# Eight-core perceiver block: x turned on the chip, a query-key group in other banks, the first attention steps in another order, zero products in TensorE's waits

## The chip, the cores and the metric

The kernel runs on all 8 cores of one Trainium2 chip. Each core works on its own 4 of 32 batch entries and exchanges nothing with the others. The metric is the device time in microseconds of the slowest core, as the median of several runs.

## The reference

One block of a perceiver: cross attention of 32 latent rows onto 257 context rows, a selective scan, and a small MLP with +1/-1 weights, each behind a layer norm and with a residual.

```python
x = x + xattn(_layernorm(x), ctx, ctx, Wq, bq, Wk, bk, Wv, bv, Wo, bo)   # x (32, 32, 256), ctx (32, 257, 256)
x = x + scan(_layernorm(x), W_x, W_dt, b_dt, A_log, D, W_out, b_out)
x = x + ffn(_layernorm(x), k0, k1, k2, s0, s1, s2)

def xattn(query, key, value, ...):          # 16 heads of 64
    q, k, v = query @ Wq + bq, key @ Wk + bk, value @ Wv + bv
    probs = softmax(q @ k.T / sqrt(64))
    return (probs @ v) @ Wo + bo
```

## The kernel before

A core has 4 x 32 = 128 rows of x, which is one tile of 128 partitions by 256 channels. The program is written by hand for each engine: SyncE issues all loads in one order (`loads`, line 283), TensorE multiplies, VectorE (DVE) and ScalarE (ACT) move and correct results, GpSimd (POOL) splits the context. Each engine runs its list strictly in order, and semaphores in `sig` tie the lists together. So the order of work is the order in which the lines stand in each engine's block.

The start runs as follows. SyncE loads `rows` first: x, x turned (`xT`, made on the host), the last context key and small columns, then the weights wq, wkT and the context, in pieces. TensorE runs `WARM[0]` = 7 products of a tile of zeros (`keep_awake`, line 407), which write bank 0 and are used by nobody. DVE takes mean and variance of x (`statistics`, line 921). TensorE turns the mean so that it lies along the free axis (line 417), DVE subtracts it from `xT` (line 930); ACT makes 1/sqrt(var) with Ln and Exp (`inverse_deviation`, lines 722 and 725), TensorE turns that (line 420), DVE multiplies (line 933). Between the turns stand 1 and 2 more zero products.

Then the attention. `queries` (lines 395 and 396) multiplies wq with the normed x in three calls, in banks 4, 5, 4; DVE adds the bias (line 954, `qT`). The keys are never formed: `query_keys(g)` (line 446) multiplies q with Wk for a group g of four heads (four groups, two banks each by `QK_BANK`). Each of the 8 banks is split into a high part, a cast by ACT (`query_keys_high`, line 736), and a low part, a subtraction by DVE (`query_keys_low`, line 960). The signals `qk_hi` and `qk_lo` count them. `scores(u)` is, for unit u (one of 4 batch entries, one of two halves of the heads), two times six products (line 403, high and low parts with the context's). It writes banks 0 and 1 or 2 and 3. DVE takes the maxima (line 967), ACT the exponentials (line 744), DVE normalises (line 977). `turn_probs(u)` (lines 486 and 490) turns the probabilities into banks 4 and 5 (the last key's into 5 or 7), ACT and DVE split them into `pT_hi` (line 757) and `pT_lo` (line 985), ACT copies the last key's (`last_probabilities`, line 764), and `weighted_context(u)` (line 403 again) multiplies them with the context into bank 6. TensorE's order is:

```python
queries(0, 0, 2); queries(1, 2, 2); query_keys(0); query_keys(1); queries(2, 4, 4)
scores(0); query_keys(2); scores(1); query_keys(3); turn_probs(0)
for s in range(2, UNITS):
    scores(s); weighted_context(s - 2); turn_probs(s - 1)
```

Values, the output projection, the scan and the MLP follow. The change touches none of them. GpSimd splits each piece of turned context into `ctxT_hi` and `ctxT_lo` (lines 318 and 312) as it lands; scores wait for it.

Of the kernel before, what the change touches and what calls it, by code (L numbers as in the profile page):

```python
# [22 lines left out]
P = 128  # L23
# [17 lines left out]
CH = NS // NCH  # L41
WARM = [7, 1, 2, 3]
EPS = 1e-5
# [5 lines left out]

ROWS = {"x": D, "xT": D, "last": TB * DC, **COLS}  # L50

# [6 lines left out]
ctxT_hi ctxT_lo ctx_hi ctx_lo  # L58
stats1_ready var1_ready ln1_ready rstd1_ready mean1_turned rstd1_turned xc1T_ready x1T_ready q_summed bq_ready q_ready qk_summed qk_hi qk_lo
scores_ready max_ready exp_done inv_ready probs_ready p_turned last_turned pT_hi pT_lo last_ready z_summed zT_ready  # L60
# [31 lines left out]
def perceiver_block(nc, ins, out):  # L92
    with ExitStack() as stack:
# [23 lines left out]
        x_in, last_key = cols["x"], cols["last"]  # L117
        xT = cols["xT"].rearrange("p (c n) -> p c n", c=DC)
        ident_sb = sb("ident", [P, P])
# [36 lines left out]
        rstd = sb("rstd", [P, 3])  # L156
        xb = sb("xb", [P, D])
        xn1T = sb("xn1T", [P, DC, P])
        (qk_hi,), in_qk_hi = region("query_keys_hi", DC * H * P, [("qk_hi", [P, DC, H // HG, TB, P], F32R)])
# [59 lines left out]
        Q_BANK = [4, 5, 4]  # L219
        QK_BANK = [6, 7, 2, 3, 6, 7, 6, 7]  # L220
        VALUES_BANK = [0, 1, 4]
# [59 lines left out]
        @block.sync  # L281
        def _(sync):
            loads = [(rows_all[:], "rows"), (wq[:, 0], "wq0"), (wq[:, 1], "wq1"), (wkT[:, 0:2], "wk0"),
                     (wkT[:, 2:4], "wk1"), (ctxT_raw[:, 0], "ctxT0"), (wq[:, 2:4], "wq2"), (ctxT_raw[:, 1], "ctxT1"),
                     (wkT[:, 4:], "wk2"), (ctxT_raw[:, 2], "ctxT2"), (ctx_raw[:, 0], "ctx0"),
                     (ctxT_raw[:, 3], "ctxT3")] + [(ctx_raw[:, b], f"ctx{b}") for b in range(1, TB)]
            loads += [(wv[:], "wv"), (wo[:], "wo"), (masks_all[:], "tri"), (wxT[:], "wxT"), (wdt[:], "wdt"),
                      (wout[:], "wout"), (k1[:], "k1"), (k0[:], "k0"), (k2[:], "k2")]
            for dst, src in loads:
                sync.dma_start(dst, ins[src]).then_inc(sig[f"{src}_in"], 16)  # L290
            for dst, src in ((bo, "bo"), (bdt, "bdt"), (dskip, "dskip"), (bout, "bout")):
                sync.dma_start(dst[:], ins[src].partition_broadcast(P)).then_inc(sig[f"{src}_in"], 16)
            sync.wait_ge(sig["ctxT_lo"], TB)
            sync.wait_ge(sig["ctx_lo"], TB)
            sync.dma_start(a_rows[:].rearrange("p i c n d -> p (i c n d)"), ins["a_rows"].partition_broadcast(P)) \
                .then_inc(sig["a_rows_in"], 16)
            sync.wait_ge(sig["y_out_ready"], 1)
            sync.dma_start(out, y_out[:]).then_inc(sig["stored"], 16)
            sync.wait_ge(sig["stored"], 16)
# [92 lines left out]
        def _(pe):  # L392
# [21 lines left out]

            pe.wait_ge(sig["ident_set"], 1)
            pe.wait_ge(sig["var1_ready"], 1)
            pe.transpose(bank(7, P), mv[:, 0, 0:1].to_broadcast([P, P]), ident).then_inc(sig["mean1_turned"], 1)
            keep_awake(WARM[1], 0)
            pe.wait_ge(sig["rstd1_ready"], 1)
            pe.transpose(bank(6, P), rstd[:, 0:1].to_broadcast([P, P]), ident).then_inc(sig["rstd1_turned"], 1)  # L420
            keep_awake(WARM[2], 0)
            pe.wait_ge(sig["x1T_ready"], 1)
# [11 lines left out]
            def query_keys(g):  # L434
                if g < 3:
                    pe.wait_ge(sig[f"wk{g}_in"], 16)
                pe.wait_ge(sig["q_ready"], min(g, 2) + 1)
                if g == 1:
                    pe.wait_ge(sig["qk_hi"], 1)
                if g >= 2:  # L440
                    queries_left(2 + 4 * (g - 2))
                for j in range(2):
                    for c in range(DC):
                        for e in range(2):
                            rows = slice(e * E, (e + 1) * E)
                            last = pe.matmul(query_keys_in_bank(g, e)[:, c, :, j, :],  # L446
                                             wkT[rows, 2 * g + j, c * P:(c + 1) * P],
                                             qT[rows, 2 * g + j, :].rearrange("p (b q) -> p b q", b=TB),
                                             start=True, stop=True)
                            if j == 1 and c == DC - 1:  # L450
                                last.then_inc(sig["qk_summed"], 1)

            def queries_left(banks):
                pe.wait_ge(sig["qk_lo"], banks)

            def scores(u):
                b, half = unit(u)
# [6 lines left out]
                if u >= 2:  # L464
                    pe.wait_ge(sig["probs_ready"], u - 1)
                for gi in range(2):
                    g = 2 * half + gi
                    if u == 0:
# [3 lines left out]
                                     [lambda k: ctxT_hi[:, b, k, :], lambda k: ctxT_lo[:, b, k, :]])  # L472
                last.then_inc(sig["scores_ready"], 1)

            def turn_probs(u):

                pe.wait_ge(sig["probs_ready"], u + 1)
                if u == 1:
                    queries_left(PAIRS)
                if u >= 1:  # L480
# [56 lines left out]
            query_keys(0)  # L537
            query_keys(1)
            queries(2, 4, 4)
            scores(0)  # L540
            query_keys(2)
# [43 lines left out]
            two(bank(5, 2 * NS), lambda k: rx1T[:, k, :], lambda k: wx_bc[:, k, :]).then_inc(sig["bc_summed"], 1)  # L585
            keep_awake(WARM[3], 1)

# [128 lines left out]
        def _(act):  # L716
            act.preload_act_table_set("natural_log_exp_and_others")

            def inverse_deviation(i):
# [6 lines left out]
                    .then_inc(sig[f"rstd{i + 1}_ready"], 1)  # L726

            act.wait_ge(sig["eps_set"], 1)
            inverse_deviation(0)
# [54 lines left out]
            query_keys_high(7)  # L784
            for s in range(1, UNITS):
                exponentials(s, 0)
                probs_high(s - 1)
                if s == 1:
                    last_probabilities(0)
                exponentials(s, 1)  # L790
# [127 lines left out]
        def _(dve):  # L918
# [8 lines left out]
            dve.wait_ge(sig["rows_in"], 16)  # L927
            statistics(0, x_in)
            dve.wait_ge(sig["mean1_turned"], 1)
            dve.tensor_tensor(xn1T[:], xT, spread(bank(7, P), 1, DC), ALU.subtract).then_inc(sig["xc1T_ready"], 1)  # L930
            dve.wait_ge(sig["xc1T_ready"], 1)
# [93 lines left out]
            maxima(1)  # L1025
            query_keys_low(6)
            query_keys_low(7)
            probs_low(0)
            normalise(1)
# [140 lines left out]
def core_inputs(a, core):  # L1170
# [10 lines left out]
    x = a["x"][mine].reshape(P, D)  # L1181
    own = {"rows": np.concatenate([x, x.reshape(P, DC, P).transpose(2, 1, 0).reshape(P, D), last, cols], axis=1)}
    for b in range(TB):
# [23 lines left out]
```

## Time and profile before

| | |
|---|---|
| time before, median of 3 runs | 95.46 us (95.45 to 95.72) |
| the profiled execution's own time | 96.03 us |
| its span, slowest core (core 2) | 94.2 us |
| spans of the eight cores | 91.8 to 94.2 us |
| busy on core 2: PE, DVE, ACT, POOL | 85.3, 61.4, 59.4, 34.2 us |
| chain that ended last: PE, DMA, ACT, DVE | 65%, 9%, 9%, 8% |

A span runs from the first to the last instruction of a core; the time of the execution has some 1.8 us around it. Engines are named PE (products), PEld (weight loads), DVE, ACT, POOL and SP. In a timeline each row gives start, duration, engine, line, operation, what is written from what, and in brackets how long the engine idled in front of it and what ended that. Rows merge several instructions where "x2" or "x16" says so. The granted clock is the share of full speed at which TensorE was allowed to run.

### The profile page before, as it was taken

Reading aid. Unit: us, or ns where it says so; the run is one execution under the profiler, and the core shown is the slowest. Engines: PE = TensorE matmul, PEld = TensorE weight load, DVE = VectorE, ACT = ScalarE, POOL = GpSimd, SP = SyncE. Lnnn points to the kernel's source line nnn. Section 1 sums busy time; section 2 is a strip of 40 time slices with the busy share of each in tenths; the row PEclk is TensorE's granted clock in tenths of the full one; section 3 lists DMA queues with packets and bytes.
Section 4 is the critical chain, followed back from the end, with each engine's and each line's share of the span. In section 5 each row is a group of like instructions: output and inputs, shape, how many; then the busy total and the mean of one; then the engine's idle time right before and its main releaser. Section 6 shows DMA issues by size and latency. Waiting matters only on the chain.

```text
span 94.2 us, 1780 instructions; the slowest of 8 cores (91.8 to 94.2 us)
## 1 busy us (share of the span) xinstructions
PE 85.3 (91%) x644; PEld 73.7 (78%) x645; DVE 61.4 (65%) x145; ACT 59.4 (63%) x141; POOL 34.2 (36%) x37
## 2 busy tenths in 40 slices
PE   4899589989699999999999999978999999999980
PEld 1258489879599999999989786644798987989970
DVE  1265552288987977977865474786998921885650
ACT  5020620188695688988999995669999712836530
POOL 3000849109615399900000008899994000000000
PEclk9999966999999999999999999999999999999999
DMA  1979999999999856993000000000000000000001
GB/s 19 254 247 298 312 277 318 342 355 325 276 343 314 177 40 114 252 332 136 0 0 0 0 0 0 0 7 0 0 0 0 0 0 0 0 7 0 0 0 56
DMA packets 4231, 11.31 MB, mean 120 GB/s; under 512 B 480, under 2 KB 1408, under 8 KB 3712
## 3 DMA queue, kind: packets, MB, share of 16 engines
q1 hardware_dynamic: 4224, 11.21, 41.1%
q8 instruction: 5, 0.08, 0.3%
q14 instruction: 2, 0.02, 0.0%
HBM read 11.08 MB, written 0.13 MB: 119 GB/s over the span
## 4 chain that ended last, share of the span: by engine, by line
PE 65%; DMA 9%; ACT 9%; DVE 8%; issue 3%; SPq 3%; DVEq 0%; ACTq 0%
PE ps L403 21%; DMA wq<-in_wq 9%; PE ps L617 8%; PE ps L684 7%; PE ps L626 4%; PE ps L531 4%; PE ps L395 3%; PE ps L396 3%; SPq L290 3%; PE ps L486 3%; PE ps L446 2%; PE ps L711 2%; ACT qk_hi L736 2%; ACT pT_hi L757 2%; ACT w L768 1%
## 5 line engine op out<-in xcount | busy, mean ns | idle before, releaser
L736 ACT CAST qk_hi<-ps 128x512 fp32r<-128x512 f32 x8 | 4.3, 589 | 11.8 <-PE ps L446 11.8
L995 DVE SCALAR_TENSOR_TENSOR zT<-last_probs,rows,ps 128x256 f32<-128x256 f32 x16 | 7.0, 477 | 4.4 <-PE ps L403 4.4
L744 ACT ACTIVATE ps<-ps,neg_max 128x257 f32<-128x257 f32 x16 | 7.4, 465 | 3.3 <-DVE neg_max L967 3.3
L312 POOL TENSOR_TENSOR ctx_lo<-ctx_raw,ctx_hi 128x512 fp32r<-128x512 f32 x4 | 5.1, 1282 | 9.4 <-ACT ctx_hi L774 9.4
L684 PE MATMUL ps<-h,w 128*128 128x256 f32 x64 | 8.2, 284 | 0.1
L617 PE MATMUL ps<-driven,tri_b 128*128 128x256 f32 x32 | 7.7, 384 | 0.5 <-DVE driven L1080 0.4
L684 PEld LDWEIGHTS ps<-h,w 128*128 128x128 f32 x64 | 7.8, 188 | 0.5 <-DVE h L1124 0.3
L357 POOL TENSOR_SCALAR w<-w_raw,sign 128x2048 fp32r<-128x2048 f32 x1 | 2.0, 1968 | 16.8 <-DVE w_raw L1013 16.8
L403 PE MATMUL ps<-pT_hi,ctx_hi 128*128 128x256 f32 x32 | 6.7, 289 | 1.0 <-DVE pT_lo L985 1.0
L617 PEld LDWEIGHTS ps<-driven,tri_b 128*128 128x128 f32 x32 | 5.8, 190 | 2.3 <-issue 1.7
L403 PE MATMUL ps<-ctxT_hi,qk_hi 128*128 128x258 f32 x32 | 7.4, 313 | 0.0
L960 DVE TENSOR_TENSOR qk_lo<-ps,qk_hi 128x512 fp32r<-128x512 f32 x8 | 5.2, 686 | 3.2 <-ACT qk_hi L736 3.2
L1088 DVE SCALAR_TENSOR_TENSOR terms<-ps,bc,inv 128x256 f32<-128x256 f32 x16 | 6.6, 476 | 0.3 <-ACT inv L876 0.3
L985 DVE TENSOR_TENSOR pT_lo<-ps,pT_hi 128x256 fp32r<-128x256 f32 x16 | 6.1, 417 | 1.1 <-ACT pT_hi L757 0.9
L403 PE MATMUL ps<-ctxT_lo,qk_hi 128*128 128x258 f32 x32 | 6.4, 283 | 0.0
L403 PE MATMUL ps<-pT_hi,ctx_lo 128*128 128x256 f32 x32 | 6.4, 282 | 0.0
L403 PE MATMUL ps<-ctxT_hi,qk_lo 128*128 128x258 f32 x32 | 6.4, 282 | 0.0
L403 PE MATMUL ps<-pT_lo,ctx_hi 128*128 128x256 f32 x32 | 6.4, 281 | 0.0
L768 ACT ACTIVATE w<-k,sign 128x1024 fp32r<-128x1024 uint8 x5 | 6.2, 1267 | 0.0
L410 PE MATMUL ps<-idle 128*128 128x512 bf16 x12 | 5.1, 553 | 1.2 <-DVE idle L919 1.2
L967 DVE TENSOR_REDUCE neg_max<-ps 128x2 f32<-128x514 f32 x8 | 5.5, 683 | 0.9 <-PE ps L403 0.9
L757 ACT CAST pT_hi<-ps 128x256 fp32r<-128x256 f32 x16 | 5.2, 380 | 1.3 <-PE ps L486 1.3
(153 smaller groups left out, 232.8 us busy)
## 6 DMA issues: line engine op xcount, KB each, us to landing
a_rows<-in_a_rows SPq DMA_DIRECT2D x1, 1536.0 KB, 11.7
ctxT_raw<-in_ctxT SPq DMA_DIRECT2D x4, 258.0 KB, 9.1
ctx_raw<-in_ctx SPq DMA_DIRECT2D x4, 256.0 KB, 10.4
wv<-in_wv SPq DMA_DIRECT2D x1, 1024.0 KB, 13.2
wo<-in_wo SPq DMA_DIRECT2D x1, 1024.0 KB, 16.1
k<-in_k SPq DMA_DIRECT2D x1, 1024.0 KB, 17.8
wq<-in_wq SPq DMA_DIRECT2D x2, 256.0 KB, 4.1
wkT<-in_wk SPq DMA_DIRECT2D x2, 256.0 KB, 6.0
```

Of the source, the lines that this page charges most:

```text
L403: last = pe.matmul(dst, lhs[i](k), rhs[j](k), start=(n == 0), stop=(n == 5))
L617: last = pe.matmul(bank(NUM_BANK[half % len(NUM_BANK)], D, j * D), tri_b[:, c * NCH + n, :], driven[c][:, :, n, :], start=True, stop=True)
L684: return pe.matmul(bank(H2_BANK[i], 2 * P, j * 2 * P), w1[:, c, f:f + P], parts(h1, c), start=first, stop=(c == FC - 1), skip_group_check= ...
L736: act.copy(query_keys_place(qk_hi, i // 2, i % 2), query_keys_in_bank(i // 2, i % 2).rearrange("p c b j q -> p c (b j) q")) \
L744: last = act.activation(exps, exps, ACT.Exp, bias=neg_max[:, u % PB, gi:gi + 1], accum_out=row_sum[:, u % PB, gi:gi + 1])
L757: act.copy(pT_hi[u % 2][:, k].rearrange("p g n -> p (g n)"), turned_place(u, k)) \
L768: act.activation(w1[:, c, :], k1[:, c, :], ACT.Identity, scale=sign1[:, 0:1], bias=sign1[:, 1:2]) \
L960: dve.tensor_tensor(query_keys_place(qk_lo, i // 2, i % 2), query_keys_in_bank(i // 2, i % 2).rearrange("p c b j q -> p c (b j) q"), query ...
L967: dve.tensor_reduce(neg_max[:, u % PB, :], ps[:, 2 * (u % 2):2 * (u % 2) + 2, 0:SK], AX.X, ALU.max, negate=True).then_inc(sig["max_ready"], 1)
L985: dve.tensor_tensor(pT_lo[u % 2][:, k].rearrange("p g n -> p (g n)"), turned_place(u, k), pT_hi[u % 2][:, k].rearrange("p g n -> p (g n)") ...
L995: last = dve.scalar_tensor_tensor(zT[:, c, half * H // 2:(half + 1) * H // 2, b * L:(b + 1) * L], last_probs[u % 2][:].rearrange("p (h q) ...
L1088: dve.scalar_tensor_tensor(terms[c][:, n, :].rearrange("p (c d) -> p c d", c=DC), bank(NUM_BANK[(2 * c + n // 2) % len(NUM_BANK)], D, (n % ...
```

## The change

- The load `rows` no longer carries `xT`. TensorE turns the two halves of x into bank 5, ACT copies them to a tile `xT`, and DVE's subtraction waits for the copy.
- `WARM` gets two more places: 5 zero products at the start instead of 7, 2 behind the turning of x, 1 and 2 as before, and 3 ahead of the wait for `qk_hi` in `query_keys(1)`. The last value, ahead of the scan, stays 3.
- The first context load goes ahead of the second wk load.
- Query-key group 2 is summed in banks 4 and 5 instead of 6 and 7. Its wait for `qk_lo` goes, group 3 waits for 2 instead of 6, and `turn_probs(0)` now waits for 6.
- The first six products of `scores(0)` stand ahead of the third call of `queries`.
- ACT's `probs_high(0)` and `last_probabilities(0)` stand ahead of the first exponential of unit 1. DVE's `probs_low(0)` stands ahead of `query_keys_low(7)`.

```diff
-WARM = [7, 1, 2, 3]
+WARM = [5, 2, 1, 2, 3, 3]
-ROWS = {"x": D, "xT": D, "last": TB * DC, **COLS}
+ROWS = {"x": D, "last": TB * DC, **COLS}
-        xT = cols["xT"].rearrange("p (c n) -> p c n", c=DC)
+        xT = sb("xT", [P, DC, P])
-        QK_BANK = [6, 7, 2, 3, 6, 7, 6, 7]
+        QK_BANK = [6, 7, 2, 3, 4, 5, 6, 7]
@@ sync
-                     (wkT[:, 2:4], "wk1"), (ctxT_raw[:, 0], "ctxT0"), (wq[:, 2:4], "wq2"), (ctxT_raw[:, 1], "ctxT1"),
+                     (ctxT_raw[:, 0], "ctxT0"), (wkT[:, 2:4], "wk1"), (wq[:, 2:4], "wq2"), (ctxT_raw[:, 1], "ctxT1"),
@@ tensor
             pe.wait_ge(sig["ident_set"], 1)
+            pe.wait_ge(sig["rows_in"], 16)
+            for c in range(DC):
+                last = pe.transpose(bank(5, P, c * P), x_in[:, c * P:(c + 1) * P], ident)
+            last.then_inc(sig["x_turned"], 1)
+            keep_awake(WARM[1], 0)
             pe.wait_ge(sig["var1_ready"], 1)
             pe.transpose(bank(7, P), mv[:, 0, 0:1].to_broadcast([P, P]), ident).then_inc(sig["mean1_turned"], 1)
-            keep_awake(WARM[1], 0)
+            keep_awake(WARM[2], 0)
             pe.wait_ge(sig["rstd1_ready"], 1)
             pe.transpose(bank(6, P), rstd[:, 0:1].to_broadcast([P, P]), ident).then_inc(sig["rstd1_turned"], 1)
-            keep_awake(WARM[2], 0)
+            keep_awake(WARM[3], 0)
...
                 if g == 1:
+                    keep_awake(WARM[5], 0)
                     pe.wait_ge(sig["qk_hi"], 1)
-                if g >= 2:
-                    queries_left(2 + 4 * (g - 2))
+                if g == 3:
+                    queries_left(2)
...
-            def scores(u):
+            def scores(u, groups=range(2)):
...
-                for gi in range(2):
+                for gi in groups:
...
-                last.then_inc(sig["scores_ready"], 1)
+                if gi == 1:
+                    last.then_inc(sig["scores_ready"], 1)
...
                 pe.wait_ge(sig["probs_ready"], u + 1)
-                if u == 1:
-                    queries_left(PAIRS)
+                if u <= 1:
+                    queries_left(6 + 2 * u)
...
             query_keys(1)
+            scores(0, [0])
             queries(2, 4, 4)
-            scores(0)
+            scores(0, [1])
@@ scalar
+            act.wait_ge(sig["x_turned"], 1)
+            act.copy(xT[:].rearrange("p c n -> p (c n)"), bank(5, D)).then_inc(sig["xT_ready"], 1)
             act.wait_ge(sig["eps_set"], 1)
             inverse_deviation(0)
...
             for s in range(1, UNITS):
+                if s == 1:
+                    probs_high(0)
+                    last_probabilities(0)
                 exponentials(s, 0)
-                probs_high(s - 1)
-                if s == 1:
-                    last_probabilities(0)
+                if s > 1:
+                    probs_high(s - 1)
@@ vector
             statistics(0, x_in)
+            dve.wait_ge(sig["xT_ready"], 1)
             dve.wait_ge(sig["mean1_turned"], 1)
...
             query_keys_low(6)
+            probs_low(0)
             query_keys_low(7)
-            probs_low(0)
```

## Rows read from the trace of the kernel before

**Rows 1.** Spans and mean granted clocks of four cores.

```profile
core 1: 94.0 us, clock 0.982
core 2: 94.2 us, clock 0.982
...
core 5: 91.8 us, clock 1.000
core 6: 93.2 us, clock 1.000
```

**Rows 2.** Timeline (start us, us, what), cores 5, 2, 6: first turned probabilities.

```profile
19.12 0.66 PE L486 MATMUL ps<-ident,probs 128*128 128x128 f32 x4
...
21.58 0.65 PE L486 MATMUL ps<-ident,probs 128*128 128x128 f32 x4
...
20.55 0.66 PE L486 MATMUL ps<-ident,probs 128*128 128x128 f32 x4
```

**Rows 3.** Timeline, core 5, from the queries to the first weighted context.

```profile
6.38 0.49 PE L395 MATMUL ps<-xn1T,wq 128*128 128x128 f32 x2 [0.16 <-DVE xn1T L933]
...
10.18 1.29 DVE L960 TENSOR_TENSOR qk_lo<-ps,qk_hi 128x512 fp32r<-128x512 f32 x2 [1.28 <-ACT qk_hi L736]
...
10.29 1.16 PE L446 MATMUL ps<-qT,wkT 64*128 64x128 f32 x16 [0.76 <-ACT qk_hi L736]
...
11.38 0.49 PE L395 MATMUL ps<-xn1T,wq 128*128 128x128 f32 x2
...
13.47 0.69 DVE L954 SCALAR_TENSOR_TENSOR qT<-ps,bq_scaled 128x512 f32<-128x512 f32 x1
...
14.79 1.16 PE L446 MATMUL ps<-qT,wkT 64*128 64x128 f32 x16
...
17.75 0.22 ACT L744 ACTIVATION_READ_ACCUMULATOR ps<-ps,neg_max 128x1 f32 x1
...
18.03 1.16 PE L446 MATMUL ps<-qT,wkT 64*128 64x128 f32 x16 [0.43 <-DVE qk_lo L960]
...
21.13 0.41 ACT L764 COPY last_probs<-ps 128x256 f32<-128x256 f32 x1
...
21.64 0.42 DVE L985 TENSOR_TENSOR pT_lo<-ps,pT_hi 128x256 fp32r<-128x256 f32 x1 [0.19 <-ACT last_probs L764]
...
22.21 0.47 PE L403 MATMUL ps<-pT_hi,ctx_hi 128*128 128x256 f32 x2 [0.78 <-DVE pT_lo L985]
```

**Rows 4.** Timeline, core 2, from the landing of x to the first queries.

```profile
3.86 0.43 DVE L923 BATCH_NORM_STATS2 stats<-rows 128x6 f32<-128x256 f32 x1 [2.73 <-DMA rows<-in_rows]
...
4.65 0.45 PE L417 MATMUL ps<-ident,mv 128*128 128x128 f32 x1 [0.29 <-DVE mv L925]
...
5.32 0.42 PE L420 MATMUL ps<-ident,rstd 128*128 128x128 f32 x1
...
6.33 0.49 PE L395 MATMUL ps<-xn1T,wq 128*128 128x128 f32 x2
```

**Rows 5.** Timeline of PE, core 2, around the wait for the third load of wq.

```profile
12.19 0.55 PE L395 MATMUL ps<-xn1T,wq 128*128 128x128 f32 x2 [0.80 <-DMA wq<-in_wq]
```

**Rows 6.** Windows: engines busy, granted clock, DMA; core 1, then core 2.

```profile
7.50:10.50 3.00, 3.00 (x16) 2.77 (x15) 1.00 (x6) 0.00 (x0) 0.41 (x1) 0.50 0.89 280
...
12.50:15.50 3.00, 3.00 (x17) 3.00 (x15) 0.80 (x2) 0.00 (x0) 2.43 (x3) 0.50 0.92 284
```

**Rows 7.** Timeline of PE, core 1: the turning of the late mean.

```profile
5.56 0.29 PE L417 MATMUL ps<-ident,mv 128*128 128x128 f32 x1 [1.30 <-DVE mv L925]
```

**Rows 8.** Timeline, core 6: two zero products, first queries.

```profile
6.22 1.06 PE L410 MATMUL ps<-idle 128*128 128x512 bf16 x2
7.08 0.73 PE L395 MATMUL ps<-xn1T,wq 128*128 128x128 f32 x2
```

**Rows 9.** DMA issues, core 2: first load (count, KB, us to landing).

```profile
rows<-in_rows SPq DMA_DIRECT2D x1, 285.5 KB, 3.1
```

**Rows 10.** Page of core 2, part 2: what DMA moved in 40 equal slices.

```profile
GB/s 19 254 247 298 312 277 318 342 355 325 276 343 314 177 40 114 252 332 136 0 0 0 0 0 0 0 7 0 0 0 0 0 0 0 0 7 0 0 0 56
```

More of the change, by code:

```diff
@@ L58 @@
 ctxT_hi ctxT_lo ctx_hi ctx_lo
-stats1_ready var1_ready ln1_ready rstd1_ready mean1_turned rstd1_turned xc1T_ready x1T_ready q_summed bq_ready q_ready qk_summed qk_hi qk_lo
+x_turned xT_ready stats1_ready var1_ready ln1_ready rstd1_ready mean1_turned rstd1_turned xc1T_ready x1T_ready q_summed bq_ready q_ready qk_summed qk_hi qk_lo
 scores_ready max_ready exp_done inv_ready probs_ready p_turned last_turned pT_hi pT_lo last_ready z_summed zT_ready
@@ L585, in _ @@
             two(bank(5, 2 * NS), lambda k: rx1T[:, k, :], lambda k: wx_bc[:, k, :]).then_inc(sig["bc_summed"], 1)
-            keep_awake(WARM[3], 1)
+            keep_awake(WARM[4], 1)
             pe.wait_ge(sig["tri_in"], 16)
@@ L928, in _ @@
             statistics(0, x_in)
+            dve.wait_ge(sig["xT_ready"], 1)
             dve.wait_ge(sig["mean1_turned"], 1)
-            dve.tensor_tensor(xn1T[:], xT, spread(bank(7, P), 1, DC), ALU.subtract).then_inc(sig["xc1T_ready"], 1)
+            dve.tensor_tensor(xn1T[:], xT[:], spread(bank(7, P), 1, DC), ALU.subtract).then_inc(sig["xc1T_ready"], 1)
             dve.wait_ge(sig["xc1T_ready"], 1)
@@ L1181, in core_inputs @@
     x = a["x"][mine].reshape(P, D)
-    own = {"rows": np.concatenate([x, x.reshape(P, DC, P).transpose(2, 1, 0).reshape(P, D), last, cols], axis=1)}
+    own = {"rows": np.concatenate([x, last, cols], axis=1)}
     for b in range(TB):
```

## The prediction

> **What bounds the kernel now.** I read the spans of the cores first. The device time is that of the slowest of eight cores, and they are far apart: core 5 needs 91.8 us, core 6 93.2, core 1 94.0, core 2 94.2 [rows 1]. The second view is the order of time on PE. The first turning of probabilities (line 486, called T0 here) starts at 19.12 us on core 5, 20.55 on core 6 and 21.58 on core 2 [rows 2]. From there to the end of the span it is 91.8 - 19.12 = 72.7, 72.7 and 72.6 us. So everything behind T0 is one rigid piece and the cores differ only by what happens in their first 21 us. The kernel's time is set by the worst start among eight.
>
> The third view says why starts differ. From the first queries to T0 core 5 takes 19.12 - 6.38 = 12.74 us [rows 2, 3], core 2 21.58 - 6.33 = 15.25 [rows 2, 4], which is 2.51 more. 0.80 of that is PE waiting for the third load of wq [rows 5]; the other 1.71 is the clock: the granted clock of core 2 is 0.50 (its 1.2 GHz level) from 12.5 to 15.5, and core 1 shows the same from 7.5 to 10.5 [rows 6]. What PE did before each fall: on core 2 it idled for the first group's cast (0.76 us on every core, as in [rows 3]) and then for wq; on core 1 it had idled 1.30 us for the late x [rows 7]. Core 6 has another form of it: two zero products there take 7.08 - 6.22 = 0.86 us, 0.43 each, and its first pair of query products lasts 0.73 instead of the 0.49 of core 5 [rows 3, 8].
>
> On an undisturbed core (5) two stalls are left in the reordered stretch: 0.43 us ahead of the last query-key group, until the low parts of the group before it have left banks 6 and 7, and 0.78 us ahead of the first weighted context (Z0), until the low part of the probabilities is there [rows 3].
>
> **The change, part by part.** All sums start from rows of core 5 and say what the other cores add.
>
> 1. *x without its turned copy in the load.* The first load shrinks from 285.5 KB [rows 9] by 128 KB to 157.5. It lands 3.1 us after its issue. If landing were all latency, nothing is gained; what there is at most is the transfer of 128 KB. Estimate: in the second and third slice, 2.4 to 7 us, the core's DMA moved 254 and 247 GB/s [rows 10], so 128 KB are 0.5 us. I take 0.3, bounds 0 and 0.5. Later loads move up as well.
>
> The Trainium skill, "DMA: Bandwidth & Descriptors", section "Latency and other measured facts", says that most of a transfer's fixed cost of about 2 us is the receipt round trip to HBM, whatever the size. By that rule alone the gain of this step would be the lower end, 0. The row of 3.1 us for 285.5 KB leaves room for both.
>
> 2. *x turned on the chip.* Added on PE: two turnings of x, on ACT one copy of 128x256, and DVE's first subtraction now waits for it. Before, with x landed at 3.86 (L), the mean is turned at L+0.79, the deviation at L+1.46, and the queries start at L+2.47 [rows 4]. A copy out of PSUM of that shape takes 0.41 [rows 3]. At full clock: x is turned at about L+0.4, the copy runs to L+0.9, and the logarithm waits for it, 0.2 later than now. The two zero products (0.22 each) end ahead of the mean's turn. So the chain is 0.2 us longer. At half clock PE itself is the chain: two turnings of some 0.24 each (estimate: one lasts 0.45 with its drain there, 2 x 0.24 are 0.48) and two zero products at 0.43 make L+1.38 before the mean can be turned, 0.6 later than now. With the 0.3 of step 1 the queries start 0.1 earlier (full clock) or 0.3 later (half clock). Bounds: 0.25 earlier, 0.6 later.
>
> 3. *Five head products instead of seven.* 7 x 0.43 end at about 4.3, 5 x 0.43 at about 3.4, so PE is idle from there to the landing of x: that hides the turnings, and costs nothing unless the clock then rises later (rival 2).
>
> 4. *Three zero products in the wait for the first cast.* 3 x 0.22 = 0.66 us into an idle stretch of 0.76 [rows 3]: nothing on the path at full clock. At half clock 3 x 0.43 = 1.3, 0.5 too long. What it should do is keep PE active ahead of the queries' third group.
>
> 5. *Context load ahead of wk1.* 256 KB forward, 256 KB back, 1.0 us at the same rate. wk1 is wanted at 10.29 and the clean start of its group shows that it has been there; the 128 KB saved return half. The wait for the third wq load, with the same bytes ahead of it less 128 KB and 0.75 us of scores in front, goes on all cores: 0.80 on core 2, 0 on core 5.
>
> 6. *First half of scores(0) ahead of the third queries.* It needs the low parts of group 0, which end at 10.18 + 1.29 = 11.47 [rows 3]; with about 0.14 of signalling PE starts at 11.61 instead of 11.38: +0.23. Six of twelve products take 0.75 us, then the queries run 12.36 to 14.14. DVE's bias step on them ended 14.16 - 11.38 = 2.78 after their start, so now at 15.14. In front of it only the other half of scores(0) is left as cover (to 14.9), so group 2 starts at 15.27 instead of 14.79: **+0.48**.
>
> 7. *Group 2 in banks 4 and 5.* Group 3 no longer waits for the low parts of group 2; it follows scores(1): 15.27 + 1.09 + 1.5 = 17.86, 0.17 earlier than 18.03, and the 0.43 stall is gone. But T0 gains nothing by that: the probabilities follow group 2's casts and then the exponentials (end 17.75 + 0.22 = 17.97, that is group 2 + 3.18), then normalising. So T0 = 15.27 + 4.33 = 19.60, +0.48, and PE idles 0.65 in front of it.
>
> 8. *Turned probabilities ahead of ACT's exponentials and DVE's last low part.* Group 3's casts on ACT end about 2.2 us after its first product (1.1 of products, two casts), now at 20.1, beside T0. ACT then does the two high parts and the last key (before: last key starts 21.13), which ends at about 21.03, as the exponential of 0.47 is behind it. DVE's second low part then runs 21.13 to 21.55 (before 21.64 to 22.06 [rows 3]), and Z0 can start at 21.70. PE comes from scores(2) at 19.60 + 0.63 + 1.46 = 21.69. So the 0.78 stall is gone and Z0 starts at 21.70 instead of 22.21: **-0.5**. What is late next: the exponentials of unit 1 and group 3's last low part are pushed back; the probabilities of unit 1 are ready at about 23.1 against 23.2 wanted, and the next low part about 0.15 us too late. I give back 0.15. Net of steps 6 to 8: **-0.35**.
>
> **The sum.** Undisturbed core: -0.35 - 0.1 = -0.45; half clock in its start: -0.35 + 0.3, about 0. Core 2: 94.2 - 2.5 - 0.4 = 91.3. Core 1: 94.0 - 1.5 (3 us at half clock) - 0.4 = 92.1. Core 6, whose first queries ran at half clock, stays: 93.2. The slowest is then between 92.1 and 93.2; I take the middle, 92.7. The profiled execution took 96.03 us, 1.83 more than its span of 94.2. 92.7 + 1.8 = **94.5 us**. The profiled execution lies 0.57 above the median of 95.46; by the same 1.83 the median's slowest span is 93.6, still 0.4 above core 6, so I take it that there too one core of eight had a fallen clock or a wait for wq. If not, see rival 1.
>
> **Rivals.**
> *1. The disturbed core is not cured.* The late x or another cause makes a clock fall somewhere anyway. For it: core 1 fell behind a late x, which the zero products of step 4 come too late for. Against: PE now has work right at the landing of x. Then only -0.35 of the order is left: 95.46 - 0.35 = 95.1, between 94.9 and 95.5.
> *2. Slower: the start stays at half clock.* With two head products less, PE idles earlier and longer where x is late, and the clock rises later. On a late core (undisturbed frame 91.8 - 6.38 + 7.0 = 92.4): +0.3 (step 2), queries 0 and 1 at half clock, 3.5 instead of 1.8 us, +1.7, step 4 too long by 0.5, order -0.35: 94.5 + 1.83 = 96.4. It is slower than 95.46 once more than half of those first queries run at half clock. For it: core 6 already shows this with seven products. Against: x lands earlier, and PE is then busy without a break.
> *3. The order gives nothing.* T0 moves by the 0.48 of step 6 and the exponentials pushed back hold Z1 by as much; with the disturbances as they are: 95.5.
>
> **How the numbers follow.** Forecast 66% (own range 93.8 to 95.0), rival 1 16%, rival 2 11%, rival 3 7%. The range goes from 93.7 (all cores at the 92.1 of core 1, less 0.2) to 95.6 (rivals 1 and 3), which leaves rival 2 and little else outside. 0.3% is about what a measurement of this kernel tells from no change. Faster: the forecast, half of rival 1, a little of 3: 0.76. Same: 0.13. Slower: 0.11.
>
> **What would show it.** Step 1 and 2: time from x's landing to the first queries 2.7 (full clock) instead of 2.2 to 2.5, landing 0.3 earlier. Step 5: no wait for wq on any core. Step 6: group 2 starts 0.5 later after group 1 than on core 5. Steps 7 and 8: no stall ahead of group 3 and Z0, about 0.65 ahead of T0, Z0 15.3 us after the first queries instead of 15.8. Clock: no window of 0.50 between 5 and 20 us on any core. Wrong if a core still shows one there, or if T0 to the end is no longer 72.7 less 0.8.

## The result and the profile after

The kernel after takes 94.11 us (median of 4 runs, 93.95 to 94.18); the kernel before took 95.59 beside it (95.45 to 95.73). The ratio is 0.984, with a 95% interval of 0.982 to 0.987: 1.6% faster. The prediction was 94.5 in a range of 93.7 to 95.6. Everywhere below, executions in which two or four cores were granted only about 0.83 of the clock and which took about 102 us or more are left out, and the ratios leave out those over 1.5% above their kernel's fastest as well.

The spans of the cores in the profiled execution (93.95 us) answer to [rows 1]:

```profile
core 0: 91.6 us, clock 1.000
core 1: 91.5 us, clock 1.000
core 2: 91.8 us, clock 1.000
core 3: 92.1 us, clock 1.000
core 4: 91.7 us, clock 1.000
core 5: 92.0 us, clock 1.000
core 6: 91.9 us, clock 1.000
core 7: 91.1 us, clock 1.000
```

All eight lie between 91.1 and 92.1; before they lay between 91.8 and 94.2. The page's line of granted clock and its chain that ended last:

```profile
PEclk9999999999999999999999999999999999999999
...
PE 79%; DVE 9%; ACT 5%; issue 2%; DVEq 0%
```

The clock is not below full in any slice (before, slices 6 and 7 of core 2 showed 0.6), and the chain holds no DMA any more. Before, the 9% of DMA in it was the third load of wq from issue to landing (8.62 us on core 2); PE itself idled 0.80 us for it [rows 5]. The timeline of core 1 (start, duration, engine, line, operation, idle in front and what ended it) is the counterpart of [rows 3, 4]:

```profile
3.69 0.43 DVE L935 BATCH_NORM_STATS2 stats<-rows 128x6 f32<-128x256 f32 x1 [2.56 <-DMA rows<-in_rows]
...
3.80 0.66 PE L418 MATMUL ps<-ident,rows 128*128 128x128 f32 x2 [0.30 <-DMA rows<-in_rows]
...
4.50 0.37 ACT L737 COPY xT<-ps 128x256 f32<-128x256 f32 x1 [2.48 <-PE ps L418]
...
6.26 0.49 PE L395 MATMUL ps<-xn1T,wq 128*128 128x128 f32 x2 [0.15 <-DVE xn1T L946]
...
9.34 0.82 PE L410 MATMUL ps<-idle 128*128 128x512 bf16 x3
...
10.09 1.16 PE L452 MATMUL ps<-qT,wkT 64*128 64x128 f32 x16
...
11.49 0.48 PE L403 MATMUL ps<-ctxT_hi,qk_hi 128*128 128x258 f32 x2 [0.24 <-DVE qk_lo L973]
...
12.29 0.38 PE L395 MATMUL ps<-xn1T,wq 128*128 128x128 f32 x2
...
14.27 0.69 DVE L967 SCALAR_TENSOR_TENSOR qT<-ps,bq_scaled 128x512 f32<-128x512 f32 x1 [1.08 <-PE ps L396]
...
15.11 1.16 PE L452 MATMUL ps<-qT,wkT 64*128 64x128 f32 x16 [0.16 <-DVE qT L967]
...
17.85 1.16 PE L452 MATMUL ps<-qT,wkT 64*128 64x128 f32 x16
...
19.25 0.66 PE L493 MATMUL ps<-ident,probs 128*128 128x128 f32 x4 [0.24 <-DVE probs L990]
...
21.05 0.42 DVE L998 TENSOR_TENSOR pT_lo<-ps,pT_hi 128x256 fp32r<-128x256 f32 x1 [0.20 <-ACT last_probs L774]
...
21.62 0.48 PE L403 MATMUL ps<-pT_hi,ctx_hi 128*128 128x256 f32 x2
```

The reader is to see five things. x is turned as soon as it has landed and copied 0.7 us later. The queries start 2.57 us after the landing (6.26 - 3.69). The three zero products fill the wait for the cast (9.34 to 10.09). The first half of scores(0) waits 0.24 us for low parts, and group 2 (15.11) waits for the bias step on q, which starts at 14.27. T0 (19.25) waits 0.24 us by the profile's count for the probabilities, and the weighted context (21.62) follows scores(2) without the 0.78 us of [rows 3]; a gap of about 0.2 us is left there, as it starts 0.15 us behind the end of the low part (21.05 + 0.42). From the first queries to T0 it is 12.99 us (12.74 on core 5 before), to the weighted context 15.36 (15.83 before). One thing did not change: the first queries start at 6.49 us on the average of the eight cores, and at 6.41 before, though x lands 0.5 us earlier (3.49 and 4.01).

### The profile page after: what moved, and what is told of

It reads as the page before. It is cut to its first block, busy times and chain, and to the rows that moved or that the text cites. A ratio compares the mean times of both kernels' runs of the same rounds, so it can differ in the third digit from the quotient of the medians.

```text
span 92.1 us, 1795 instructions; the slowest of 8 cores (91.1 to 92.1 us)
## 1 busy us (share of the span) xinstructions
PE 85.4 (93%) x650; PEld 73.5 (80%) x650; DVE 61.5 (67%) x145; ACT 59.7 (65%) x142; POOL 34.2 (37%) x37
## 4 chain that ended last, share of the span: by engine, by line
PE 79%; DVE 9%; ACT 5%; issue 2%; DVEq 0%
PE ps L403 23%; PE ps L625 8%; PE ps L692 7%; PE ps L395 5%; PE ps L410 5%; PE ps L396 4%; PE ps L493 4%; PE ps L634 4%; PE ps L538 4%; PE ps L452 3%; PE ps L719 2%; PE ps L497 2%; ACT qk_hi L746 2%; DVE qk_lo L973 1%; PE ps L567 1%
## 5 line engine op out<-in xcount | busy, mean ns | idle before, releaser
L410 PE MATMUL ps<-idle 128*128 128x512 bf16 x16 | 6.7, 537 | 1.2 <-DVE idle L931 1.2
L318 POOL CAST ctxT_hi<-ctxT_raw 128x516 fp32r<-128x516 f32 x4 | 2.5, 614 | 9.1 <-DMA ctxT_raw<-in_ctxT 9.1
```

The source lines that it names most:

```text
L410: pe.matmul(bank(b), idle[:, 0:P], idle[:], start=True, stop=True)
```

## The experiments

All of them are runs on eight cores, three rounds or more beside the kernel before. The time is a maximum over eight cores, so I also read the spans of all cores in all executions of a kernel. "Late cores" are those with a span of 92.8 us or more; "median core" is the median over all cores and executions.

| kernel | median us | median core | late cores |
|---|---|---|---|
| before (60 executions) | 95.67 | 92.4 | 159 of 480 |
| after | 94.11 | 91.7 | 0 of 32 |
| e1, no zero products at the cast | 94.16 | 91.5 | 2 of 32 |
| e2, these alone | 95.50 | 92.2 | 14 of 72 |
| e3, order alone | 95.28 | 92.1 | 19 of 80 |
| e4, x turned alone | 94.59 | 92.1 | 4 of 56 |
| e5, scores(0) whole again | 93.55 | 91.1 | 0 of 32 |
| e6, splits back | 94.52 | 92.2 | 0 of 32 |
| e7, no zero products behind the turning | 95.07 | 91.6 | 22 of 80 |
| e8, all but the x turning | 95.30 | 91.75 | 20 of 80 |
| e9, zero products at the landing, full load | 96.10 | 92.9 | 38 of 64 |

The kernel before did not do equally well beside all of them: beside e1 to e4 its median core was at 92.3 with 63 of 200 late, beside e5 to e8 at 92.2 with 32 of 152, beside e9 to e12 at 92.75 with 64 of 128. The ratio to the kernel before, from the comparison of each: e1 0.985 (0.977 to 0.993), e2 1.000 (0.995 to 1.005), e3 0.996 (0.991 to 1.001), e4 0.993 (0.988 to 0.998), e5 0.982 (0.977 to 0.987), e6 0.990 (0.987 to 0.993), e7 0.994 (0.991 to 0.997), e8 1.000 (0.997 to 1.003), e9 1.003 (1.000 to 1.007).

### e1: without the zero products in the cast's wait

```diff
-WARM = [5, 2, 1, 2, 3, 3]
+WARM = [5, 2, 1, 2, 3, 0]
```

> The kernel after, without the three zero products in the wait for the first cast. Theory A (the clock fell because two idle stretches lay close together, 0.76 us for the cast and 0.4 to 0.8 for the third load of wq, and the second is gone by the other order and the smaller load): same as after, 94.1 +- 0.15 us, no core with a granted clock under 0.99, PE idle 0.75 us ahead of group 1. Theory B (the zero products are what keeps the clock): some core falls to half clock as cores 1 and 2 did before, at least 1.5 us on it, slowest span 93 or more, 94.8 to 95.5 us.

Same as after, as theory A has it. The idle stretch is back (PE of core 0, the groups 0 and 1):

```profile
8.31 1.16 PE L452 MATMUL ps<-qT,wkT 64*128 64x128 f32 x16
10.23 1.16 PE L452 MATMUL ps<-qT,wkT 64*128 64x128 f32 x16 [0.76 <-ACT qk_hi L746]
```

and nothing falls for it in the profiled execution. One execution in four had a core at 93.7 with a recorded clock of 1.000 (95.68 us; the ratio of 0.985 is without it), so that these products never help is not shown. That they are not what brings the gain is shown together with e2.

### e2: the zero products alone

```diff
                 if g == 1:
+                    keep_awake(3, 0)
                     pe.wait_ge(sig["qk_hi"], 1)
```

> The kernel before, with only the three zero products ahead of the wait for the first cast. Theory A: the fall behind the wait for wq goes (core 2 before), the wait itself (0.4 to 0.8 us) and the fall on a core with late x (core 1 before) stay: 95.0 to 95.4 us. Theory B: all falls go, 94.4 to 94.8 us. A third reading, that the zero products only cost time: 95.6 or more.

No difference: the ratio is 1.000. Both named outcomes were lower than what came. Together with e1: this part of the change is worth nothing that these runs can show.

### e3: the order alone

The kernel before with steps 6 to 8 of the prediction and nothing else (`QK_BANK`, the half of `scores(0)`, the moved splits on ACT and DVE). The load order, step 5, is the old one.

> The kernel before, with only the new order (first half of scores(0) ahead of the third queries, group 2 in banks 4 and 5, the two moved splits): x turned still comes from the host, zero products and load order as before. By the rows of after: an undisturbed core gains 0.45 us from its first queries on, and the wait for wq is covered by scores. Theory A: only falls behind a late x are left, 94.6 to 95.1 us. Theory B: falls stay as before, 95.0 to 95.3 us.

95.28, the upper end of B. The median core gains 0.2 us on that of the kernel before beside it (92.3), but 19 of 80 cores stay late. One form of a late core is to be seen on PE of core 6, span 93.5 us:

```profile
5.08 0.45 PE L417 MATMUL ps<-ident,mv 128*128 128x128 f32 x1 [0.72 <-DVE mv L930]
...
6.81 0.74 PE L395 MATMUL ps<-xn1T,wq 128*128 128x128 f32 x2
7.34 0.63 PE L396 MATMUL ps<-xn1T,wq 128*128 128x128 f32 x2
...
9.90 0.63 PE L396 MATMUL ps<-xn1T,wq 128*128 128x128 f32 x2
10.46 1.17 PE L447 MATMUL ps<-qT,wkT 64*128 64x128 f32 x16
```

The first pair of query products lasts 0.74, the next starts 0.53 later, and the pitch stays 0.43 per pair up to 9.90. Core 5 before needed 0.22 (its second and third pair and its group 0):

```profile
6.71 0.39 PE L396 MATMUL ps<-xn1T,wq 128*128 128x128 f32 x2
6.93 0.39 PE L395 MATMUL ps<-xn1T,wq 128*128 128x128 f32 x2
...
8.37 1.16 PE L446 MATMUL ps<-qT,wkT 64*128 64x128 f32 x16
```

By this pitch all sixteen query products of core 6 run at half clock, so that its group 0 starts 3.65 us after the first queries, where core 5 needed 1.99 (8.37 - 6.38). Its zero products had taken about 0.43 each (5.96 to 6.81 for two) from the start of the program on: the clock did not fall here, it had not risen yet.

The order alone has another price, which the expectation did not name. The first half of scores(0) now wants the split first context some 1.6 us sooner, and with the old load order it is not there. Five of the eight cores wait for it, 0.45 to 1.29 us. One of them is core 7, late with 93.1:

```profile
13.27 0.51 PE L403 MATMUL ps<-ctxT_hi,qk_hi 128*128 128x258 f32 x2 [1.22 <-POOL ctxT_lo L312]
```

In the profiled executions of after and e8, which load the context ahead of wk1, no core waits for it. So e3 is not the price of the order as it stands in after.

### e4: x turned alone

The kernel before with the load cut to 157.5 KB, the two turnings, the copy, five head products and two behind the turning.

> The kernel before, with only x turned on the chip (load of 157.5 KB, five zero products ahead, two behind the turning). Theory A: x lands 0.3 to 0.6 us earlier and PE starts work with it, so no core falls behind a late x; the wait for wq shrinks by 0.4 but stays on some cores, and with it a fall: 94.9 to 95.5 us. Rival (the smaller load is most of the whole gain): 94.4 to 94.8 us.

94.59, 0.993 of the kernel before in the comparison. Late cores fall from one in three to 4 of 56. This is the middle of the rival's range, and a larger gain than theory A gave it. In the profiled execution its slowest core is core 2 with 93.3, and that one waits 1.44 us for the third wq load.

### e5: scores(0) whole behind the third queries

```diff
             query_keys(1)
-            scores(0, [0])
             queries(2, 4, 4)
-            scores(0, [1])
+            scores(0)
```

> The kernel after, with scores(0) whole again behind the third queries (step 6 of the prediction undone). Theory A (step 6 costs an undisturbed core 0.4 us through the bias step it leaves uncovered, and gives cover for the wait for wq): cores whose wq is there reach group 2 about 0.4 us sooner, the others wait 0.2 to 0.6 us for wq again: 93.8 to 94.3 us. Theory C (that cover is what removed the mid-way fall of the clock): some core falls again, 94.6 to 95.4 us.

Less time than either theory gave it. Its median is 93.55 against 94.11, its median core 91.1 against 91.7, and no core is late. The timeline of core 2: third queries, group 2, T0, weighted context:

```profile
11.31 0.49 PE L395 MATMUL ps<-xn1T,wq 128*128 128x128 f32 x2
...
14.73 1.16 PE L452 MATMUL ps<-qT,wkT 64*128 64x128 f32 x16
...
18.91 0.66 PE L493 MATMUL ps<-ident,probs 128*128 128x128 f32 x4 [0.28 <-DVE probs L989]
...
21.23 0.47 PE L403 MATMUL ps<-pT_hi,ctx_hi 128*128 128x256 f32 x2
```

From the first queries (6.39 on this core) to T0 it is 12.52 us, 0.47 less than on core 1 of after. The median of the eight cores is 12.75 against 13.02, as some wait for loads. The price is as expected: where wq is late, PE waits again. Core 5 of the same execution has the longest such wait, and with 92.5 us it is the slowest of the eight:

```profile
12.90 0.49 PE L395 MATMUL ps<-xn1T,wq 128*128 128x128 f32 x2 [1.11 <-DMA wq<-in_wq]
```

Theory C falls: no clock fell for it. e5 and after were not run beside each other, and their ratios to the kernel before (0.982 and 0.984) have overlapping intervals, so the times alone do not show that e5 is the faster one. What speaks for it is the timeline, and that its median core is 1.1 us under that of the kernel before beside it, against 0.8 for e1, which has the order of after.

### e6: the splits of the probabilities back

Step 8 undone: on ACT `exponentials(1, 0)` ahead of `probs_high(0)`, on DVE `query_keys_low(7)` ahead of `probs_low(0)`.

> The kernel after, with the splits of the first probabilities back behind the exponential (ACT) and behind the last low part (DVE), step 8 undone. By the prediction's ledger the weighted context then starts 0.5 us (0.4 to 0.8) later on every core: 94.5 to 94.8 us. Rival (PE has slack behind it that takes the delay up, as with the 0.15 given back): 94.1 to 94.3 us.

94.52, in the expected range; the median core is 0.5 us slower than that of after. PE and DVE of core 3: T0, second low part, weighted context:

```profile
19.29 0.66 PE L493 MATMUL ps<-ident,probs 128*128 128x128 f32 x4 [0.24 <-DVE probs L988]
...
21.54 0.42 DVE L996 TENSOR_TENSOR pT_lo<-ps,pT_hi 128x256 fp32r<-128x256 f32 x1 [0.17 <-ACT last_probs L774]
...
22.11 0.47 PE L403 MATMUL ps<-pT_hi,ctx_hi 128*128 128x256 f32 x2 [0.49 <-DVE pT_lo L996]
```

The weighted context starts 2.82 us after T0 (2.37 on core 1 of after), and 0.49 us of idle time stand in front of it again. By the end of the span 0.3 of these 0.45 us are left: from T0 it is 72.3 to 72.6 us here, 72.0 to 72.3 on all cores of after but core 3 (72.6). The rest of the 0.5 may be loads: five cores of this execution wait 0.17 to 0.92 us for wk, and core 1 waits 0.88 us for the third wq load, although scores(0) stands ahead of it as in after.

### e7: no zero products behind the turning of x

```diff
-WARM = [5, 2, 1, 2, 3, 3]
+WARM = [5, 0, 1, 2, 3, 3]
```

> The kernel after, without the two zero products behind the turning of x. Theory A (at half clock these two are 0.6 us of the chain ahead of the queries, and the turning alone keeps PE active enough): queries start 0.4 to 0.6 us sooner after the landing of x on cores still at half clock, 93.6 to 93.9 us. Theory D (they are needed for the clock to rise): cores stay at half clock into the queries, 94.4 to 95.2 us.

Theory D, clearly: 95.07. The chain ahead of the queries did get shorter, 6.52 - 3.73 = 2.8 us from landing to queries on core 0 against 3.1 on six cores of after, less than theory A's 0.4 to 0.6. But seven of eight cores ran into the queries at half clock. Core 0, with the turnings, the mean, first and last pair of query products and group 0:

```profile
3.85 0.66 PE L418 MATMUL ps<-ident,rows 128*128 128x128 f32 x2 [0.34 <-DMA rows<-in_rows]
4.43 0.48 PE L422 MATMUL ps<-ident,mv 128*128 128x128 f32 x1
...
6.52 0.73 PE L395 MATMUL ps<-xn1T,wq 128*128 128x128 f32 x2
...
9.60 0.63 PE L396 MATMUL ps<-xn1T,wq 128*128 128x128 f32 x2
10.17 1.25 PE L452 MATMUL ps<-qT,wkT 64*128 64x128 f32 x16
```

The last pair starts 3.08 us after the first; at full clock it is 1.6 to 1.7.

### e8: all but the x turning

The kernel after with x turned from the host, seven head products, none behind the landing.

> The new order and the three zero products in the cast's wait, but x turned comes from the host, seven products at the head, loads in the new order. Theory A (what is left to the x turning is the cure of cores at half clock behind a late x): still one core of eight or more at 92.8 us or over in most runs, 94.8 to 95.3 us, as e3. Theory B (the zero products were what e3 lacked): 94.2 to 94.5 us.

95.30, theory A: 20 of 80 late cores (32 of 152 in the kernel before beside it), though the median core is at 91.75. So neither the order nor the filled wait nor the load order cures late cores. What cures them is in the x part. The two cores with the largest spans of the profiled execution have different causes: core 2 (93.0) runs its query products at the doubled pitch, core 3 (92.7) waits 1.36 us for the first wk load.

### e9: the same work on PE at the landing, with the full load

```diff
-WARM = [7, 1, 2, 3]
+WARM = [5, 1, 2, 3]
...
             pe.wait_ge(sig["ident_set"], 1)
+            pe.wait_ge(sig["rows_in"], 16)
+            keep_awake(3, 0)
             pe.wait_ge(sig["var1_ready"], 1)
```

> The kernel before, with five head products instead of seven and three zero products right behind the landing of x: the same work on PE as in e4, but no turning, no copy, the full load of 285.5 KB and x turned from the host. Theory E (what cures the cores at half clock is PE work from the landing of x on, nothing else): few cores at 92.8 us or over, 94.6 to 95.0 us. Theory F (it is the smaller and earlier load): as before, 95.3 to 95.7 us.

Neither: 96.10, at 1.003 hardly different from the kernel before, and more than half of its cores are late, as half of those of the kernel before are beside it. PE of core 0, span 93.6 us: three zero products behind the landing, the turning of the mean, first and last pair of query products:

```profile
5.07 1.44 PE L410 MATMUL ps<-idle 128*128 128x512 bf16 x3 [1.56 <-DMA rows<-in_rows]
6.30 0.42 PE L419 MATMUL ps<-ident,mv 128*128 128x128 f32 x1
...
8.01 0.44 PE L395 MATMUL ps<-xn1T,wq 128*128 128x128 f32 x2
...
9.63 0.39 PE L396 MATMUL ps<-xn1T,wq 128*128 128x128 f32 x2
```

PE idles 1.56 us for the load and then runs the chain at half clock, but the queries no longer: the last pair starts 1.62 us after the first, which is full clock. So it is on six of the eight cores (1.62 to 1.88); core 3 has 2.01, and only core 7 (2.96) runs most of them at the doubled pitch. What makes these cores late is something else. x lands at 4.32 us on their average, and the queries follow 3.0 to 3.1 us later, where the kernel before needs 2.2 to 2.5, since the three zero products at half clock stand ahead of the mean's turning. As a forecast of the time theory E falls; that PE work from the landing on brings the clock up is what the trace shows on seven of eight cores.

### e10 to e12: load orders under e5, and after once more

```diff
# e10: e5 with
-                     (ctxT_raw[:, 0], "ctxT0"), (wkT[:, 2:4], "wk1"), (wq[:, 2:4], "wq2"), (ctxT_raw[:, 1], "ctxT1"),
+                     (wkT[:, 2:4], "wk1"), (ctxT_raw[:, 0], "ctxT0"), (wq[:, 2:4], "wq2"), (ctxT_raw[:, 1], "ctxT1"),
# e11: e5 with
+                     (wkT[:, 2:4], "wk1"), (wq[:, 2:4], "wq2"), (ctxT_raw[:, 0], "ctxT0"), (ctxT_raw[:, 1], "ctxT1"),
```

> e5 (the kernel after with scores(0) whole behind the third queries) with the load order of before, wk1 ahead of the first context. In e5 four cores of eight waited 0.2 to 0.4 us for wk1 at group 1. Theory A (that wait is on the path): those cores start group 1 sooner, 93.4 to 93.6 us against e5's 93.6. Rival (the first context then comes late for scores(0), or the slowest core is another): no change, 93.6 to 93.9 us.

> e10 with the third wq load (512 KB) ahead of the first context as well: the wait for wq (1.1 us on one core of e5) goes, the context lands 0.9 to 1.7 us later. Its split on GpSimd takes 1.9 us and is wanted at 13.0. Theory A: 93.3 to 93.6 us. Rival (the first context is then the late one): scores(0) waits 0.3 to 1 us for it, 93.9 to 94.6 us.

> The kernel after once more, beside the three above on the same chip: 94.0 to 94.3 us, no core at 92.8 us or over.

By their times inconclusive: there are three executions each of e10 (93.84, 94.54, 94.92) and e11 (93.92, 94.22, 94.86) and one of e12 (94.49). The ratios of e10 and e11 to the kernel before, 0.988 (0.982 to 0.993) and 0.987 (0.982 to 0.992), tell them neither from e5 nor from after. Both theories A are missed.

The trace of e11 does show its rival. No core waits for wq ahead of the third queries, but four wait 0.38 to 0.97 us for the split of the first context; core 5:

```profile
14.08 0.50 PE L403 MATMUL ps<-ctxT_hi,qk_hi 128*128 128x258 f32 x2 [0.97 <-POOL ctxT_lo L312]
```

e12 missed its expectation. 94.49 lies above 94.0 to 94.3, and one of 28 cores of e12 whose die kept its full clock stood at 93.2. So "0 of 32 late" is what four executions of after gave, and not a promise. In its profiled execution four cores wait 0.24 to 0.73 us for wk. Which load order is best under e5 stays open.

## Why the prediction was right, and where its steps missed

The direction came out, and so did the frame: the slowest start among eight cores sets the time, and starts are what changed. The predicted gain was 1.0 us of the median, the measured one 1.5. That the number came as near as it did is partly luck, as the steps show:

- **What the slow cores suffer from** was misread in kind. The prediction took the two falls of the clock at 7.5 and 12.5 us of cores 1 and 2 [rows 6] for the typical case and core 6 [rows 8] for another form. In the 60 executions of the kernel before, 159 cores had 92.8 us or more, and only 9 of them show a mean granted clock under 0.99, as cores 1 and 2 did. The profiled executions of the kernel before, e2, e3 and e8 have seven late cores: two with the recorded fall, four whose query products run at the doubled pitch with a recorded clock of 1.000, and one that waits for wq and for the context. So the commonest form seen is core 6's, and e3 shows it in full: a clock that has not risen when the queries begin. Rival 2 priced that correctly (+1.7 for queries 0 and 1), but as a danger of the change; it is what the kernel before did.
- **Step 1** was too small. Over the profiled executions of the five kernels with the full load DVE starts on x at 4.05 us on average (40 cores), over those of the nine with the cut load at 3.45 (72 cores): 0.6 us, not 0.3, and beyond the upper bound of 0.5. From issue to landing it is 3.29 and 2.69 us, the same 0.6. The Trainium skill, "DMA: Bandwidth & Descriptors", section "Latency and other measured facts", puts the fixed cost of about 2 us on the receipt round trip; taken alone that gave 0, and the rows do not agree with a gain of 0. A fixed cost says nothing of what fewer bytes bring, so the 0 did not follow from it. The bytes at the rates of [rows 10] would be 0.5 us.
- **Step 2** held. From landing to queries it is 2.57 us on cores 1 and 7 of after (full clock, 2.7 foretold) and 3.12 to 3.17 on the other six (half clock, 3.1). With half clock on six of eight cores the chain is 0.6 us longer on average, and the 0.6 of step 1 are spent on it: the queries start no earlier than before. What the x part gains is mainly the clock at which they then run.
- **Step 3**, nothing from two head products less: no run takes this alone. With the cut load PE idles at most 0.50 us for x in the profiled execution of after; with the full load and five head products (e9) it idles up to 1.56.
- **Step 4**: the three zero products cost nothing, as said, and are worth nothing that can be measured (e1, e2). That they keep the clock up for the third queries is not borne out: without them no recorded clock of e1 is under 0.99.
- **Step 5**: the wait for wq is gone from every core of the profiled execution of after, though core 1 of e6, with the same loads and the same order up to there, still waits 0.88 us. That the context came forward matters more than the step said: without it half of scores(0) waits for the context (e3). The sentence that wk1 would still be there in time missed: core 7 of after waits 0.33 us for it, and three cores of e5 wait 0.18 to 0.37.
- **Step 6**: +0.48 foretold for T0; e5 measures 0.47 on the timeline. Group 2 starts 5.02 us after group 1, 4.98 foretold.
- **Step 7** missed. It said that T0 gains nothing from the stall ahead of group 3, since the probabilities set it. On core 5 before they did not: T0 started at 19.12, when PE was through with group 3 (18.03 + 1.09) [rows 2, 3], and the probabilities had been ready since 18.90 (18.21 + 0.69), as this row of DVE shows:

```profile
18.21 0.69 DVE L977 TENSOR_TENSOR probs<-ps,inv_sum 128x514 f32<-128x514 f32 x1
```

With the stall gone T0 follows group 2 by 4.14 us (19.25 - 15.11) instead of 4.33. So it came 12.99 us after the first queries, not 13.22, and the idle time in front of it is 0.24 by the profile, not 0.65.

- **Step 8**: the weighted context starts 15.36 and 15.33 us after the queries on cores 1 and 0; foretold was 15.3. It did not profit from the earlier T0, since ACT's work behind group 3's casts sets it, and that the step had right: ACT's copy of the last key ends 14.69 us after the queries on core 1 (20.53 + 0.42 - 6.26), 14.65 foretold. e6 gives step 8 alone 0.45 us at this point. Of the 0.15 given back, 0.07 show: the next T is 3.60 us behind (26.80 - 23.20 on core 0) instead of the usual 3.53. The sign "T0 to the end 72.7 less 0.8" came out as less 0.4 to 0.7 on seven cores, and as less 0.1 on core 3, which idled another 0.40 us at 43 us, where the profile shows no wait.
- **The sum** put the slowest core between 92.1 and 93.2 and took the middle. Over four executions the slowest was at 92.1 to 92.3, and in the one with a trace no core is in core 6's state. That is the 0.4 us between forecast and result: the prediction kept the half-clock start of one core. The middle of 92.1 and 93.2 was a choice and not a sum, and the 92.1 came from taking a recorded fall off core 1, which is a rare form of late core.

Rival 1 (not cured) and rival 2 (start stays at half clock) did not happen in the traced execution of after. The mechanism of rival 2 is real: e7 has it on seven of eight cores, at 95.07 where the rival gave 96.4. Without the x part (e8) late cores stay and the time is 95.3; rival 1 gave 95.1 for that. Rival 3 (the order gives nothing) did not happen either, though e3 cannot be told from no change: there late cores and the wait for the context hide what the order gains. With the late cores nearly gone, e4 and after are 94.59 and 94.11, 0.48 us apart, near the 0.35 of the sum.

**What the cure is.** Three runs vary the two parts of the x change. Cut load and zero products behind the landing: 0 of 32 late. Cut load without these products (e7): 22 of 80. Full load with such products (e9): 38 of 64. The counts alone would say that both are needed for the clock, but the two runs are late for different reasons.

- *The clock.* after and e7 differ by two zero products behind the turning, and their ratios (0.984 and 0.994) have intervals apart. With the products no core of the profiled execution has more than 1.88 us from the first to the last pair of query products; without them seven of eight have 2.17 to 3.08. This is shown. e9 has the clock up early on seven of eight cores with the full load, but its queries also start 0.9 us later than in after, so it is the weaker evidence.
- *The landing.* Work on PE behind the landing lengthens the chain by about 0.6 us, and the cut load pays that back. With both, queries start at 6.49 us on average (6.41 before); with the work alone (e9), at 7.36.

e4 has both parts and nothing else, and 4 of 56 late cores; the one in its trace waits 1.44 us for wq. e9's late landing goes with its load: on the same chip the cut load of e10 to e12 lands at 3.40 to 3.61 us on average, the full one of e9 at 4.32. What stays open: no run has the cut load with nothing but zero products behind the landing, and e9 has neither the turnings nor the copy, so whether the turning of x matters beyond being work on PE was not tried.

## What to carry to other kernels

When the time is the maximum over cores, read every core's start before any chain: here eight copies of one program differed by how late their loads came and whether TensorE's clock had risen when real work began. A load cut to what the first step needs, with work on TensorE from its landing to the first real product, gave 0.7% alone (e4) and 1.6% on top of the new order (e8 against after); the order gave 0.4% alone (e3, within the noise) and 0.9% on top of it (after against e4). And a reordering that covers one wait should be priced by what it uncovers: half of scores(0) covered a wait for wq that six of the eight cores of e5 do not have, and uncovered 0.5 us of a bias step on all of them. Work that moves forward also wants its own inputs sooner: in e3 it waited up to 1.29 us for them.

## What the runs showed of the hardware that was not expected

The first load of 128 partitions landed 0.6 us sooner for 128 KB less (285.5 to 157.5 KB; averages over 40 and 72 cores), where the rates of [rows 10] would give 0.5. On the same chip the spread between the cores of one execution is as large as the effect: 2.7 to 4.0 us from issue to landing in the kernel before.

A granted clock of 1.000 in the records did not mean full speed in the first microseconds. Core 6 of e3 shows pairs of products at a pitch of 0.43 instead of 0.22 us up to 9.9 us, which reads as the 1.2 GHz level, while the window over four of these pairs (engines busy, granted clock, DMA share, GB/s) gives 1.00:

```profile
8.00:9.90 1.90, 1.90 (x11) 1.90 (x10) 0.42 (x1) 0.00 (x0) 0.16 (x1) 1.00 0.93 275
```

The pitch of equal products is the reading to trust there.
